# Score banks, turn bank and the turn order of a graph attention stage

## The edit

Scores of node tiles 0 and 1 have four banks of their own and are issued one after the other; tile 2 uses the first two banks again. Turned tiles have one bank, so that a turn waits until VectorE has read the tile before it. The two heads' outputs share one bank, so that the second `pv` waits for the first one's sum. The order of work within a turn is written anew on TensorE, ScalarE and VectorE. In the last turn, the three parts of the output projection are spread differently around the last turns and `pv`.

```diff
@@ -64,13 +64,13 @@
 H_SCALE = 1024.0
 H_SUM_MAX = 1024.0
 
-BANK_PROJ, BANK_SCORE, BANK_TURN, BANK_PV = 0, 3, 5, (2, 7)
-BANK_GSUM = 7
+BANK_PROJ, BANK_SCORES, BANK_TURN, BANK_PV = 0, (3, 4, 6, 7, 3, 4), 5, 2
+BANK_GSUM = 2
 BANK_VALUES = (3, 4, 5, 6, 7, 2)
 BANK_HID, BANK_Y = 0, 2
 VALUE_PARTS = [(n, c) for n in range(NT) for c in range(2)]
-H_BANKS = ((2, 7), (0, 1), (2, 7))
-O_BANKS = (0, 1, 3, 4, 5, 6)
+H_BANKS = ((2, 5), (0, 1), (2, 5))
+O_BANKS = (0, 1, 3, 4, 6, 7)
 LAG = 1
 TURNS = PAIRS + LAG + 1
 
...
@@ -637,9 +637,7 @@
                     if i < PAIRS and k < G_PAIRS[i]:
                         magnitudes()
 
-                turn(f, 2)
                 turn(f, 3)
-                gamma(3)
                 if i == PAIRS:
                     split_out(3)
                 if i == TURNS - 1:
@@ -648,14 +646,14 @@
                 exp(p, 0)
                 exp(p, 1)
                 turn(f, 4)
+                exp(p, 2)
                 turn(f, 5)
+                exp(p, 3)
                 if i == PAIRS:
                     split_out(4)
                 if i == TURNS - 1:
                     signs(0, 0, 1)
                 gamma(2)
-                exp(p, 2)
-                exp(p, 3)
                 if i == PAIRS:
                     split_out(5)
                     split_out(6)
@@ -663,19 +661,21 @@
                 if i == 0:
                     split_pair(0)
                 pv_move(f, 0)
+                turn(p, 0)
+                gamma(0)
                 pv_move(f, 1)
-                turn(p, 0)
                 turn(p, 1)
-                gamma(0)
+                exp(p, 4)
                 pv_out(f)
-                exp(p, 4)
                 exp(p, 5)
                 gamma(1)
                 if i == PAIRS:
                     split_out(7)
+                turn(p, 2)
                 project_out(i, 1)
                 if i == 0:
                     split_pair(1)
+                gamma(3)
 
             for i in range(TURNS):
                 stage2(i)
...
@@ -966,6 +966,7 @@
             def thresholds():
 
                 dve.wait_ge(gsum_all, 1)
+                dve.wait_ge(pv_done, 2 * PAIRS - 2)
                 step(v.tensor_scalar(gsum[:], bank[BANK_GSUM][:, N:N + 2], 1.0 / (F * D), None, ALU.mult))
                 v.tensor_scalar(thr[:], gsum[:], EPS, 0.5, ALU.add, ALU.mult).then_inc(gsum_all, 1)
 
@@ -983,43 +984,40 @@
             def stage2(i):
 
                 p, f = i - LAG, i - LAG - 1
-                turn(f, 2)
                 turn(f, 3)
-                norm(f, 4)
-                norm(f, 5)
                 if i == TURNS - 1:
                     thresholds()
                     ternary(0, 0, 0)
-                mask_scores(p, 0)
-                mask_scores(p, 1)
+                for k in range(4):
+                    mask_scores(p, k)
                 turn(f, 4)
-                turn(f, 5)
+                norm(p, 0)
                 if i == PAIRS:
                     sum_magnitudes()
+                turn(f, 5)
                 if i == TURNS - 1:
                     ternary(0, 0, 1)
-                mask_scores(p, 2)
-                mask_scores(p, 3)
-                norm(p, 0)
-                norm(p, 1)
+                for k in range(1, 4):
+                    norm(p, k)
                 project_out(i, 0)
                 if i == 0:
                     split_pair(0)
                     make_mask(0)
                 pv_sum(f, 0)
-                pv_sum(f, 1)
+                turn(p, 0)
                 if i == PAIRS:
                     dve.wait_ge(w_hi_made, STAGE2 + 4 + 3)
                     v.tensor_tensor(wo_lo[:, 2], raw[:, WO_IN_SLOT[2]], wo_hi[:, 2].bitcast(F32),
                                     ALU.subtract).then_inc(wo_lo_made[2], 1)
-                turn(p, 0)
-                turn(p, 1)
+                pv_sum(f, 1)
                 mask_scores(p, 4)
                 mask_scores(p, 5)
+                turn(p, 1)
                 if f >= PAIRS - 2:
                     pv_low(f)
-                norm(p, 2)
-                norm(p, 3)
+                norm(p, 4)
+                norm(p, 5)
+                turn(p, 2)
                 project_out(i, 1)
                 if i == 0:
                     split_pair(1)
@@ -1212,14 +1210,14 @@
                     pe.wait_ge(proj_lo_made, STAGE1 + 2 * p + 2)
                     if p == 0:
                         pe.wait_ge(v2_lo_made, len(VALUE_PARTS))
-                wait(pe, score_max, p * 6 + 2 * n)
+                wait(pe, score_max, (p * 6, p * 6 - 2, p * 6 + 2)[n])
                 at = slice(n * P, (n + 1) * P)
                 (q_hi, k_hi), (q_lo, k_lo) = qk_hi[p % 2], qk_lo[p % 2]
                 for l, r, first, last in ((q_hi, k_hi, True, False), (q_hi, k_lo, False, False),
                                           (q_lo, k_hi, False, True)):
                     for h in range(2):
                         rows = slice(HD * h, HD * h + HD)
-                        ins = t_.matmul(bank[BANK_SCORE + h][:, 0:N], l[rows, at], r[rows], start=first, stop=last)
+                        ins = t_.matmul(bank[BANK_SCORES[2 * n + h]][:, 0:N], l[rows, at], r[rows], start=first, stop=last)
                         if last:
                             ins.then_inc(scored, 1)
 
@@ -1228,9 +1226,9 @@
                 if not 0 <= p < PAIRS:
                     return
                 pe.wait_ge(normed, p * 6 + k + 1)
-                wait(pe, turn_lo, p * 6 + k - 1)
+                wait(pe, turn_lo, p * 6 + k)
                 for n in range(NT):
-                    ins = t_.transpose(bank[BANK_TURN + (k + 1) % 2][:, n * P:(n + 1) * P],
+                    ins = t_.transpose(bank[BANK_TURN][:, n * P:(n + 1) * P],
                                        probs[:, k, n * P:(n + 1) * P], ident[:])
                 ins.then_inc(turned_done, 1)
 
@@ -1239,15 +1237,15 @@
                 if not 0 <= p < PAIRS:
                     return
                 pe.wait_ge(turn_lo, p * 6 + 5 + h)
-                wait(pe, pv_summed, p * 2 - 1 + h)
+                wait(pe, pv_summed, p * 2 + h)
                 if p == PAIRS - 2 and h == 1:
                     pe.wait_ge(gsum_made, 1)
                     t_.matmul(bank[BANK_GSUM][:, N:N + 2], ones[:], gsum[:], start=True, stop=True).then_inc(gsum_all, 1)
-                if p == PAIRS - 1 and h == 1:
+                if p == PAIRS - 1 and h == 0:
                     pe.wait_ge(gsum_all, 2)
                 for m in range(NT):
                     for part in (pT_hi[h], pT_lo[h]):
-                        ins = t_.matmul(bank[BANK_PV[h]][:, 0:N], v2_of[h][:, m, p], part[:, m],
+                        ins = t_.matmul(bank[BANK_PV][:, 0:N], v2_of[h][:, m, p], part[:, m],
                                         start=m == 0 and part is pT_hi[h], stop=m == NT - 1 and part is pT_lo[h])
                 ins.then_inc(pv_done, 1)
 
@@ -1256,32 +1254,33 @@
                 p, f = i - LAG, i - LAG - 1
                 proj(i, 0)
                 score(p, 0)
+                score(p, 1)
+                turn(f, 4)
                 proj(i, 1)
-                turn(f, 4)
                 turn(f, 5)
-                score(p, 1)
                 proj(i, 2)
                 pv(f, 0)
+                turn(p, 0)
+                proj(i, 3)
                 pv(f, 1)
-                turn(p, 0)
+                score(p, 2)
                 turn(p, 1)
-                proj(i, 3)
-                score(p, 2)
                 proj(i, 4)
+                turn(p, 2)
                 proj(i, 5)
-                turn(p, 2)
                 turn(p, 3)
 
             for i in range(TURNS - 1):
                 stage2(i)
             last = PAIRS - 1
-            out_part(2, range(4))
+            out_part(2, range(3))
             turn(last, 4)
+            out_part(2, range(3, 5))
             turn(last, 5)
-            out_part(2, range(4, 7))
+            out_part(2, range(5, 7))
+            pv(last, 0)
             for y in range(2):
                 out_part(y, (6,))
-            pv(last, 0)
             pv(last, 1)
             out_part(3, range(7))
 
```

More of the change, by code:

```diff
@@ L607, in turn @@
                     a.activation(pT_hi[h][:, :, n * P:(n + 1) * P],
-                                 bank[BANK_TURN + (k + 1) % 2][:, 0:N].rearrange("p (a b) -> p a b", a=NT),
+                                 bank[BANK_TURN][:, 0:N].rearrange("p (a b) -> p a b", a=NT),
                                  ACT.Copy).then_inc(turn_hi, 1)
@@ L615, in pv_move @@
                     eng.wait_ge(pv_done, p * 2 + h + 1)
-                    a.activation(pv_tail[rows], bank[BANK_PV[h]][others, 0:N], ACT.Copy).then_inc(pv_moved, 1)
+                    a.activation(pv_tail[rows], bank[BANK_PV][others, 0:N], ACT.Copy).then_inc(pv_moved, 1)
             def pv_out(p):
@@ L907, in mask_scores @@
                     dve.wait_ge(scored, p * 6 + k + 1)
```

(4 more changed lines are left out.)

## What the kernel has to compute

```python
# x: 384 x 1024; q, k, v: first projections of layernorm(x)
q2 = (q @ wiq.T + biq).reshape(N, H, D).transpose(1, 0, 2)   # H = 16, D = 64
k2 = (k @ wik.T + bik).reshape(N, H, D).transpose(1, 0, 2)
v2 = (v @ wiv.T + biv).reshape(N, H, D).transpose(1, 0, 2)
scores = jnp.einsum('hnd,hmd->hnm', q2, k2) * scale + mask[None]
attn = jax.nn.softmax(scores, axis=-1)
out = jnp.einsum('hnm,hmd->hnd', attn, v2)
...
x = x + (out.transpose(1, 0, 2).reshape(N, OUT_F) @ wo.T + bo)
# then x + ffn(layernorm(x)), weights quantized to -1, 0, 1
```

## The kernel as it stood

| what | us |
|---|---|
| median of three runs | 514.32 (513.72 to 515.28) |
| profiled execution, its own time | 516.26 |
| profiled execution, span | 514.5 |
| TensorE matmul busy | 470.3 (91%) |
| VectorE busy | 343.1 (67%) |
| ScalarE busy | 317.4 (62%) |

### Its profile

The page is one execution under the profiler, slowest core; times in us unless marked ns, Lnnn a source line. Parts: engine busy times, 40 slices in busy tenths (PEclk is TensorE's granted clock), DMA queues, the critical chain, the costliest instruction groups (busy, mean ns, idle before and its releaser), DMA issues.

```text
span 514.5 us, 8169 instructions
## 1 busy us (share of the span) xinstructions
PE 470.3 (91%) x2611; PEld 363.8 (71%) x2611; DVE 343.1 (67%) x804; ACT 317.4 (62%) x547; POOL 200.1 (39%) x171
## 2 busy tenths in 40 slices
PE   0999899999996569999999989889999999999992
PEld 0999899998886458989898768765555555555550
DVE  4988666766635497878878686677576756565642
ACT  7525778876656147777887853155656565656551
POOL 4678777777776117545545630001011000000001
PEclk9999999999999669999999999999999999999997
DMA  7996999999984933554464263016756565656513
GB/s 280 353 380 234 391 367 376 391 362 365 344 320 157 358 126 94 194 204 146 184 243 166 90 239 124 0 43 204 240 185 217 188 217 180 216 190 219 185 41 122
DMA packets 38564, 114.93 MB, mean 223 GB/s; under 512 B 7238, under 2 KB 12172, under 8 KB 38540
## 3 DMA queue, kind: packets, MB, share of 16 engines
q1 hardware_dynamic: 35372, 114.59, 62.5%
q0 software_dynamic: 3168, 0.06, 0.5%
HBM read 109.41 MB, written 5.21 MB: 223 GB/s over the span
## 4 chain that ended last, share of the span: by engine, by line
PE 58%; DMA 14%; issue 8%; DVE 8%; POOL 6%; ACT 3%; SPq 1%; POOLq 0%; ACTq 0%
PE bank L1307 16%; PE bank L1340 16%; DMA mask_table<-value,cell 8%; PE bank L1113 6%; POOL mask_table L448 6%; PE bank L1114 5%; PE bank L1115 5%; DMA stream<-in_ffn_slabs 3%; PE bank L1222 3%; PE bank L1233 3%; PE bank L1250 3%; DMA hT_lo<-mask_table 1%; DVE w_lo L780 1%; DVE mask_n L894 1%; DMA rows_i<-in_edge_rows 1%
## 5 line engine op out<-in xcount | busy, mean ns | idle before, releaser
L448 POOL DMA_INDIRECT mask_table<-value,cell x99 | 110.5, 1116 | 32.6 <-issue 28.3
L980 DVE SCALAR_TENSOR_TENSOR tern<-stream,thr,sgn 128x1024 f16<-128x1024 f32 x64 | 79.5, 1280 | 20.2 <-PE bank L1340 18.5
L1307 PE MATMUL bank<-h_hi,tern 128*128 128x384 f16 (+2 forms) x272 | 83.6, 317 | 2.5 <-DVE h_lo L1047 2.5
L1307 PE MATMUL bank<-h_lo,tern 128*128 128x384 f16 (+2 forms) x272 | 83.6, 317 | 0.0
L552 ACT ACTIVATE stream<-stream 128x1024 f32<-128x1024 f32 x64 | 67.6, 1058 | 21.0 <-DMA stream<-in_ffn_slabs 20.5
L579 ACT ACTIVATE sgn<-stream,thr 128x1024 f16<-128x1024 f32 x64 | 69.8, 1133 | 2.4 <-DVE thr L970 2.4
L1113 PE MATMUL bank<-hT_hi,w_hi 128*128 128x384 f32 x184 | 61.7, 335 | 1.5 <-DVE w_lo L780 1.4
L1115 PE MATMUL bank<-hT_hi,w_lo 128*128 128x384 f32 x184 | 61.5, 334 | 0.0
L1114 PE MATMUL bank<-hT_lo,w_hi 128*128 128x384 f32 x184 | 61.5, 334 | 0.0
L1340 PE MATMUL bank<-tern,act_hi 128*128 128x512 f16 x192 | 57.3, 379 | 1.1 <-DVE act_lo L1078 1.1
L599 ACT ACTIVATE probs<-probs,sm 128x384 f32<-128x384 f32 x48 | 29.2, 610 | 47.0 <-DVE sm L908 46.1
(11 more groups left out here) (164 smaller groups left out, 1002.3 us busy)
## 6 DMA issues: line engine op xcount, KB each, us to landing
stream<-in_ffn_slabs SPq DMA_DIRECT2D x128, 512.0 KB, 4.3
raw<-in_w_slabs SPq DMA_DIRECT2D x56, 512.0 KB, 5.3
probs<-key_scratch SPq DMA_DIRECT2D x11, 576.0 KB, 7.3
mask_table<-zeros SPq DMA_DIRECT2D x5, 576.0 KB, 8.3
mask_table<-value,cell POOLq DMA_INDIRECT x99, 5.6
xs<-in_x SPq DMA_DIRECT2D x3, 512.0 KB, 4.8
out<-xs SPq DMA_DIRECT2D x6, 256.0 KB, 2.2
hT_hi<-mask_table SPq DMA_DIRECT2D x4, 192.0 KB, 2.7
```

The costliest lines, as they stand in the source:

```text
L448: g.indirect_dma_start(out=tables[t], out_offset=bass.IndirectOffsetOnAxis(ap=cell[:, c:c + 1], axis=0), in_=value[:, c:c + 1], in_offset= ...
L980: v.scalar_tensor_tensor(out=tern[:, m, u], in0=stream[:, 2 * m + u], scalar=thr[:, m:m + 1], in1=sgn[:, m, u], op0=ALU.is_gt, op1=ALU.min ...
L1307: ins = t_.matmul(bank[BANK_HID + u][:, at], tern[:, 0, u, ko * P:(ko + 1) * P], h[:, ko, at], start=(ko == 0 and part == 0), stop=(ko == ...
```

## Expected

TensorE was taken to bound turns 2 to 7: waits of 2.5 us less the gain give 2.2 us in six turns, 13 us, plus perhaps 1 us at each end, less an allowance for shorter waits: 528 us, range 517 to 534.

## Timing with the edit

The kernel now needs 3.4% more time.

| | before | after |
|---|---|---|
| median, us | 514.8 (513.72 to 516.48, 4 runs) | 532.74 (530.62 to 533.25, 4 runs) |
| ratio to before, 95% interval | | 1.0342 (1.0315 to 1.037) |
| span of the profiled execution, us | 514.5 | 531.5 |
| TensorE matmul busy, us | 470.3 (91%) | 470.8 (89%) |

The kernel became 3.4% slower. TensorE is busy for as long as before; it waits more. The chain that ended last, of the kernel after, answers to the earlier trace rows: start, us, engine and line (L1231 is now the transposes, L1248 the product with the values, L1220 the scores).

The account below looks back on a forecast made before the run.

Parts of the forecast that it names:

- TensorE bounds turns 2 to 7: In turns 2 to 7 TensorE never idles, so the 15.25 us period grows wherever TensorE is made to wait.
- The last turned tile of a turn waits 1.4 us: At a turn's last transposes, TensorE waits some 1.4 us for ScalarE and VectorE to empty the single turn bank.
- the 4.8 us set against TensorE's 3.4 us of work: After tile 2 is scored, other engines need about 4.8 us while TensorE has some 3.4 us of work left.
- Two more waits of about 0.5 us: Earlier in a turn, TensorE waits about 0.5 us each for the fifth turned tile and the second product.
- Fewer changes of matmul height: Tiles 0 and 1 scored back to back: some four steps of about 0.1 us go away in a turn.
- three more separate groups of transposes: On TensorE, splitting transposes adds back about as much, leaving a net gain of 0.1 to 0.2 us a turn.
- Turn 8 should stay: Turn 8, already bound by ScalarE and VectorE, was to keep its length.
- the first pair and the last turn may add 1 us each: At the two ends of the kernel, outside the six full turns, a possible loss of 1 us each.
- An earlier softmax: Opposite case: buffers empty sooner, waits vanish, turn 8 shortens by 3 us, 511 us in all; faster by over 0.3%: 0.11.
- The time, 528 us: Whole kernel: predicted 528 us, 517 to 534 held 8 times in 10; slower had 0.83.
- The deduction for waits that might be shorter than read: In the total, an allowance of no stated size for waits somewhat shorter than read from the profile.
- the 2.2 us reckoned: In each of six turns, waits of about 2.5 us less the gain: 2.2 us, 13 us in all.

## Afterwards

### Why the prediction was right, and where it was off

The main cause of the slowdown is the single bank for turned tiles. With that bank alone doubled, and every order of instructions left as changed, the kernel took 518.01 us in place of 532.74, and a turn 15.69 us in place of 17.87. The bank of the heads' outputs is the second cause: with it doubled as well, the kernel took 514.23 us, as before the change within its interval. The new order of the engines costs nothing without the shared banks, but it sets how long a shared bank stays taken: moving one magnitude sum on ScalarE shortened a turn by 0.68 us. No run had the shared banks with the old orders, so what they would cost there stays open. The Trainium skill, page "PSUM — Partial Sum Buffer", section "PSUM bank collisions raise a hardware error", states that two engines may not use the same bank in the same 32 partitions at the same time. No run here shows such a collision; what the traces show is the price of handing the bank on in turn.

- *TensorE bounds turns 2 to 7, so every wait put on it counts in full.* Right. Before the change it had no idle time from 200 to 280 us; after it, a turn grew by 2.62 us, and its four waits add up to 2.91 us; the 0.3 us between them agrees with the 0.34 us by which a turn with both banks doubled was shorter than before the change.
- *The last turned tile of a turn waits 1.4 us, since ScalarE has a magnitude sum ahead of the copy that empties the bank.* The place and the cause are right, with 1.40 us in the trace, but the size was partly luck. The pieces listed for the other engines add up to 4.4 us (one copy and one subtraction at half of a pair's time), not to the 4.8 us set against TensorE's 3.4 us of work; with 4.4 the wait would have come out at 1.0 us. In the trace, 4.33 us pass from the start of masking to the end of the read that frees the bank (241.48 to 245.81). Nearly 0.5 us more came from something not listed: the scores were done at about 241.00, and masking stood behind VectorE's sum of the second output until 241.44. Nor is the sum's 1.05 us all to be had: with the magnitude sum moved behind the copy, a turn became only 0.68 us shorter, because VectorE's normalization of the last tile then stood ahead of the read that frees the bank.
- *Two more waits of about 0.5 us, one until the fifth turned tile is read out and one ahead of the second product.* Right in place, a little small: 0.62 us (it stands ahead of the sixth tile) and 0.64 us. A fourth wait, 0.25 us ahead of the pair's third tile, was not in the sum.
- *Fewer changes of matmul height (64 rows for scores, 128 for all else) gain about 0.4 us a turn, and three more separate groups of transposes take most of it back; net 0.1 to 0.2 us.* This step failed in its second half. A group of three transposes between full-height matmuls takes 0.24 us and a group of six 0.57 us, with the same 0.09 us behind either, so the split costs nothing; the sum had put some 0.2 to 0.3 us on it without a row. With both banks doubled, a turn took 14.91 us, against 15.25 us before the change. The first half holds: into and out of a group of half-height matmuls, two steps each took 0.27 to 0.28 us in place of 0.17 us, 0.4 us for a group, and a turn has one group fewer. The Trainium skill, page "TensorEngine Tiling (Array Packing)", section "Key Properties", states that TensorE drains when the tiling mode changes. The trace fits this, with 0.2 us more over the two steps at a change between 64*128 and 128*128; that draining is what takes this time, no run shows.
- *Turn 8 should stay, the first pair and the last turn may add 1 us each.* Turn 8 was missed: it grew by 1.0 us, from 18.5 to 19.5. There the chain runs through ScalarE's and VectorE's work, and the shared banks lengthen it too: the mask passes of the third node tile in turns 7 and 8 were 18.42 us apart before the change, 19.51 us after it and 18.73 us with both banks doubled. An earlier softmax made turn 8 no shorter by this measure in either. The first pair added 1.7 us and the last turn 1.1 us.
- *The time, 528 us against 532.74.* The deduction for waits that might be shorter than read was wrong in sign. A full turn grew by 2.6 us in place of the 2.2 us reckoned; the ends added some 2 us more than forecast. The stretch up to the first pair's mask passes ran 2.6 us shorter in the profiled execution, on a chain whose instructions the change leaves alone, so the profiled span may understate the loss in the turns.

### What to carry to other kernels

A buffer is not free when its reader could start, but when the reader's own queue has got there: to price one bank in place of two, list for the emptying engines everything that stands ahead of the copy, from the event that lets them start, and set it against the work that the producer has left. On an engine that never idles such a wait counts in full, once for each hand-over. A bank that is used for only part of a turn can be lent to another purpose for the rest: here two borrowed banks gave back all of the loss, with a few added waits and no other order.

### What was not expected of the hardware

Transposes of a 128x128 tile in 32-bit cost the same split as grouped: between full-height matmuls, three took 0.24 us and six 0.57 us on TensorE, each with 0.26 in place of 0.17 us for the step behind them. The change between half-height and full-height matmuls is what costs, and over two steps rather than one: 0.27 and then 0.28 us in place of 0.17 us, both into a group of scores and out of it, 0.4 us for a group.
